# A graph layer's last scatters: one more group without a wait for the group ahead, and a first pair that waits for VectorE's rows only

### Which function is being tuned?

```python
aggr = jax.ops.segment_sum(edge_features, receivers_idx, num_segments=num_vertex)
collected = jnp.concatenate([vertex_features, aggr], axis=-1)
h = jax.nn.relu(collected @ W1 + b1)
h = jax.nn.relu(h @ W2 + b2)
x = _layernorm(x + (h @ W3 + b3), axis=-1)
```

### What was edited?

`CLOSE` moves one group forward, so that three groups (`NEAR`) scatter without waiting for the group ahead. The counts that this needs become ten instead of six: four of 512 columns, four of 1024 and two of 1536. The rows of `dst` that they read get a buffer of their own, of three loads instead of two, and no later load waits for the counts. One more turn of four steps is written out ahead of the first loop. A group's first two scatters wait for VectorE's rows (`y_done`) only, and the wait for ScalarE's rows (`y_part_done`) moves in front of the first scatter that reads them; the wait for the group ahead, where there is one, comes first.

```diff
@@ -93,7 +93,8 @@
     assert edge_tail == edge_lanes * TAIL_SUB and 0 < edge_lanes <= LANES
     CHUNKS = GROUPS * SUB + TAIL_SUB
     STEPS = FIRST_EDGE + GROUPS + 1
-    CLOSE = GROUPS - 1
+    CLOSE, NEAR = GROUPS - 2, 3
+    COUNTS = (NEAR - 1) * SUB + TAIL_SUB
 
     ZERO_SUB, CLEAR_RUNS = 2, 5
     CLEAR = LANES * ZERO_SUB * CLEAR_RUNS
@@ -137,7 +138,7 @@
 
 
 
-    loops = [(2 * RING, min(CLEARS, ADD0 - 2)),
+    loops = [(3 * RING, min(CLEARS, ADD0 - 2)),
              (ADD0 + RING, ADD_END - RING), (ADD_END + RING, PLAIN - RING),
              (FIRST_EDGE + 6, FIRST_EDGE + GROUPS - 3)]
 
@@ -218,8 +219,9 @@
         to_spare_all = sb("to_spare_all", [LANES, CHUNKS])
         below = sb("below", [LANES, CHUNKS])
         n_above = sb("n_above", [LANES, SUB])
-        written = sb("written", [LANES, SUB + TAIL_SUB, 2, STEP], BF16)
-        n_written = sb("n_written", [LANES, 2, SUB])
+        dst_near = sb("dst_near", [LANES, NEAR, STEP], INT32)
+        written = sb("written", [LANES, 2, NEAR, STEP], BF16)
+        n_written = sb("n_written", [LANES, NEAR, SUB])
         n_both = sb("n_both", [LANES, SUB])
         to_spare = sb("to_spare", [LANES, SUB])
         shift = sb("shift", [LANES, SUB])
@@ -270,7 +272,7 @@
         own_shift_done, own_known = sem("own_shift_done"), sem("own_known")
         n_above_done, out_spare_done, out_shift_done, out_known = (
             sem("n_above_done"), sem("out_spare_done"), sem("out_shift_done"), sem("out_known"))
-        written_loaded = [sem(f"written_loaded{n}") for n in range(2)]
+        near_loaded = [sem(f"near_loaded{n}") for n in range(NEAR)]
         n_written_done, n_both_done = sem("n_written_done"), sem("n_both_done")
         cleared = sem("cleared")
         added = sem("added")
@@ -377,9 +379,8 @@
                          dst[GROUPS * STEP:n_edges].rearrange("(p j) -> p j", j=TAIL_SUB)
                          ).then_inc(dst_loaded, 16)
             load_tile(Step(0, 2))
-            for n in range(2):
-                load_dst_row(dst_add[:, (CLOSE - 1 + n) % 2, :], written_loaded[n], CLOSE - 1 + n,
-                             STEP)
+            for n in range(NEAR):
+                load_dst_row(dst_near[:, n, :], near_loaded[n], CLOSE - 1 + n, STEP)
 
             sp.wait_ge(constants, 5)
 
@@ -407,8 +408,6 @@
                     last = gc == GROUPS
 
                     reached(sp, sums_done, ahead.count(plus=-2))
-                    if gc < 2:
-                        sp.wait_ge(n_written_done, SUB + TAIL_SUB)
                     load_dst_row(dst_add[:, gc % 2, :], dst_add_loaded[gc % 2], group,
                                  edge_tail if last else STEP)
                     load_edges(gc, group, edge_lanes if last else LANES, TAIL_SUB if last else SUB)
@@ -555,14 +554,16 @@
                         rows_of = out_at[:, f.slot(2)]
                     else:
                         rows_of = out_i[:, f.c * SUB:f.c * SUB + J]
-                    if J > act_norms(step):
-                        reached(pool, y_done, step.count(plus=1))
-                    reached(pool, y_part_done, step.count(plus=1))
                     if 1 <= f.c < CLOSE:
                         reached(pool, scattered[(step - 1).slot(RING)],
                                 (f - 1).turns(RING, 16 * SUB, 16 * SUB))
+                    if J > act_norms(step):
+                        reached(pool, y_done, step.count(plus=1))
                     apart()
                     for j in range(J):
+                        if j == J - act_norms(step):
+                            reached(pool, y_part_done, step.count(plus=1))
+                            apart()
                         nc.gpsimd.indirect_dma_start(
                             out=out[:, :], in_=y[0:P, step.c // 2 % 2, step.c % 2, j, :],
                             in_offset=None, out_offset=bass.IndirectOffsetOnAxis(
@@ -709,15 +710,14 @@
 
             def count_written(n):
 
-                group, j = (CLOSE, n) if n < SUB else (GROUPS, n - SUB)
-                P = LANES if n < SUB else edge_lanes
-                which = slice((CLOSE - 1) % 2, (CLOSE - 1) % 2 + 1) if n < SUB else slice(0, 2)
-                for m in range(2 if group == GROUPS else 1):
-                    dve.wait_ge(written_loaded[m], 16)
+                of = n // SUB
+                group, j, P = CLOSE + of, n % SUB, edge_lanes if of == NEAR - 1 else LANES
+                dve.wait_ge(near_loaded[of], 16)
+                reached(dve, n_written_done, n - 1)
                 nc.vector.tensor_scalar(
-                    written[0:P, n, 0:which.stop - which.start, :], dst_add[0:P, which, :],
+                    written[0:P, n % 2, 0:of + 1, :], dst_near[0:P, 0:of + 1, :],
                     dst_f[0:P, group * SUB + j:group * SUB + j + 1], None, ALU.is_equal, ALU.add,
-                    accum_out=n_written[0:P, group - CLOSE, j:j + 1]).then_inc(n_written_done, 1)
+                    accum_out=n_written[0:P, of, j:j + 1]).then_inc(n_written_done, 1)
 
             def mark_out_count(group, P, J):
                 if group.c < GROUPS:
@@ -739,7 +739,7 @@
                 reached(dve, out_spare_done, group.count(plus=1))
                 n = n_above
                 if group.c >= CLOSE:
-                    dve.wait_ge(n_written_done, SUB + TAIL_SUB)
+                    dve.wait_ge(n_written_done, COUNTS)
                     nc.vector.tensor_tensor(n_both[0:P, 0:J], n_above[0:P, 0:J],
                                             n_written[0:P, group.c - CLOSE, 0:J], ALU.add
                                             ).then_inc(n_both_done, 1)
@@ -884,7 +884,7 @@
                     mark_out_row(*out_group)
                 if exists(s + 1):
                     add_bias3(dve, nc.vector, s + 1)
-                if 2 <= s.c < 2 + SUB + TAIL_SUB:
+                if 2 <= s.c < 2 + COUNTS:
                     count_written(s.c - 2)
 
             run_slots(dve, slot)
```

### What does the profiler show before the change?

One profiled execution on the slowest core, in us unless ns is written; L12 is line 12 of the kernel. 1 busy time (PEld: TensorE's weight loads), 2 busy tenths in 40 slices (PEclk: granted clock), 3 DMA queues, 4 the chain that ended last, 5 costly groups with the idle time before them and its releaser, 6 DMA issues.

```text
span 1309.1 us, 25878 instructions
## 1 busy us (share of the span) xinstructions
PE 1273.5 (97%) x7662; PEld 1122.4 (86%) x7662; DVE 1162.1 (89%) x2552; ACT 980.3 (75%) x1703; POOL 512.5 (39%) x525
## 2 busy tenths in 40 slices
PE   6999999999999999999999999999999999999992
PEld 5888888888888888888888888888898888888882
DVE  4998888888888999999999999999988888888884
ACT  5878787878788878887888788878866656565652
POOL 0000000000000555655556556555422767666764
PEclk9999999999999999999999999999999999999997
DMA  8567766776664577687786776875634444444521
GB/s 298 168 243 254 282 239 242 247 281 241 242 213 177 169 219 234 203 240 213 208 253 203 218 239 197 240 216 162 199 99 154 120 123 138 132 139 133 143 81 55
DMA packets 94421, 257.12 MB, mean 196 GB/s; under 512 B 17190, under 2 KB 31136, under 8 KB 81996
## 3 DMA queue, kind: packets, MB, share of 16 engines
q1 hardware_dynamic: 63552, 207.69, 45.3%
q0 software_dynamic: 30816, 48.78, 16.8%
HBM read 116.85 MB, written 142.03 MB: 198 GB/s over the span
## 4 chain that ended last, share of the span: by engine, by line
PE 97%; DVE 1%; issue 1%; ACT 1%; POOL 0%; DMA 0%; ACTq 0%; POOLq 0%; DVEq 0%
PE z L933 57%; PE z L974 27%; PE xT L901 10%; PE xT L988 3%; POOL out_dram L566 0%; DMA xin<-in_x_dram 0%; DVE y L866 0%; DVE h_lo L679 0%; ACT h_hi L596 0%; DVE stats L871 0%; ACT x_hi L588 0%; ACT z L598 0%; DVE x_lo L671 0%; DVE mean_var L880 0%; ACT std L626 0%
## 5 line engine op out<-in xcount | busy, mean ns | idle before, releaser
L596 ACT ACTIVATE h_hi<-z,bias 128x512 fp32r<-128x512 f32 (+1 forms) x492 | 339.5, 690 | 198.2 <-PE z L933 191.2
L598 ACT ACTIVATE z<-z,bias 128x512 f32<-128x512 f32 (+1 forms) x492 | 324.3, 659 | 0.0
L679 DVE TENSOR_TENSOR h_lo<-z,h_hi 128x1024 fp32r<-128x1024 f32 (+1 forms) x246 | 296.8, 1207 | 3.6 <-ACT z L598 3.6
L671 DVE TENSOR_TENSOR x_lo<-xT,x_hi 128x1024 fp32r<-128x1024 f32 (+1 forms) x122 | 148.4, 1216 | 72.3 <-ACT x_hi L588 70.6
L524 POOL DMA_INDIRECT aggr_table<-sums,add_at x98 | 167.0, 1704 | 112.0 <-DMA aggr_table<-sums,add_at 70.3
L974 PE MATMUL z<-hi_w,h_hi 128*128 128x256 f32 (+1 forms) x980 | 198.7, 283 | 2.1 <-DVE y L866 2.1
L974 PE MATMUL z<-hi_w,h_lo 128*128 128x256 f32 (+1 forms) x980 | 196.5, 281 | 0.0
L974 PE MATMUL z<-lo_w,h_hi 128*128 128x256 f32 (+1 forms) x980 | 196.5, 282 | 0.0
L651 ACT ACTIVATE y<-y,minus_mean,rstd 128x256 f32<-128x256 f32 (+1 forms) x344 | 182.9, 595 | 1.9 <-DVE minus_mean L815 1.9
L871 DVE BATCH_NORM_STATS2 stats<-y 128x6 f32<-128x256 f32 (+1 forms) x490 | 172.2, 414 | 6.1
L974 PEld LDWEIGHTS z<-hi_w,h_hi 128*128 128x128 f32 (+1 forms) x980 | 159.0, 189 | 12.2 <-issue 2.2
(11 more groups left out here) (87 smaller groups left out, 2056.1 us busy)
## 6 DMA issues: line engine op xcount, KB each, us to landing
aggr_table<-zeros SPq DMA_DIRECT2D x40, 1280.0 KB, 9.8
out_dram<-y SPq DMA_DIRECT2D x48, 1024.0 KB, 4.0
xin<-in_x_dram SPq DMA_DIRECT2D x47, 1024.0 KB
dst_add<-in_dst_dram SPq DMA_DIRECT2D x50, 256.0 KB, 4.3
e_in<-in_edge_attr_dram SPq DMA_DIRECT2D x24, 512.0 KB, 5.1
x_edge<-xg SPq DMA_DIRECT2D x24, 512.0 KB, 5.9
xin<-x_edge SPq DMA_DIRECT2D x24, 512.0 KB, 5.0
xg<-in_x_dram,x_from POOLq DMA_INDIRECT x98
```

The costliest lines, as they stand in the source:

```text
L596: nc.scalar.activation(hi[:, step.slot(2), m, 0:N], z[:, m, 0:N], ACT.Relu, bias=bias[:, m:m + 1]).then_inc(high_done, 1)
L598: nc.scalar.activation(z[:, m, 0:N], z[:, m, 0:N], ACT.Relu, bias=bias[:, m:m + 1]).then_inc(relu_done, 1)
L671: nc.vector.tensor_tensor(lo[:, :, 0:N], xT[:, :, 0:N], hi[:, :, 0:N].bitcast(FP32), ALU.subtract).then_inc(x_split, 1)
L679: nc.vector.tensor_tensor(lo[:, step.slot(2), :, 0:N], kept[:, :, 0:N], hi[:, step.slot(2), :, 0:N].bitcast(FP32), ALU.subtract).then_inc( ...
```

### How fast was the old version?

| | before |
|---|---|
| median of 3 runs | 1310.94 us (1308.52 to 1311.26) |
| the profiled execution | 1310.86 us, span 1309.1 us |
| PE / DVE / ACT / POOL busy | 97% / 89% / 75% / 39% |
| chain that ended last | PE 97%, DVE 1%, issue 1%, ACT 1% |
| idle time of DVE before `x_lo` (L671, 122 times) | 72.3 us, of it 70.6 for ACT |

### Did it help?

Run time stayed within half a per cent, down by 0.2%.

| | before | after |
|---|---|---|
| median, 16 runs each | 1310.82 us | 1307.52 us |
| ratio of the times, with 95% interval | | 0.998 (0.9972 to 0.9987) |
| the profiled execution | 1310.86 us, span 1309.1 | 1306.28 us, span 1304.3 |
| PE / DVE / ACT / POOL busy | 97% / 89% / 75% / 39% | 97% / 90% / 75% / 40% |

By the ratio and its interval the kernel is faster by 0.13 to 0.28%, on the border of 0.2%; between the medians it is 3.30 us, or 0.25%. Executions of either kernel fall into two groups about 2.3 us apart (before 3 near 1308.47 and 13 near 1310.88, after 8 near 1306.47 and 8 near 1308.82), so a median also tells how many of each there were; within a group the change is worth 2.0 and 2.1 us.

What follows compares the result with a forecast made beforehand. The prediction took TensorE to bound nearly the whole run (97% of the span), with GpSimd's scatters setting the end. From 1310.94 us it took 2.37 us in the tail and added nothing for the counts: 1308.5 us, range 1306.7 to 1310.8.

Steps and rivals of the forecast that it cites:

- The mechanism: GpSimd's tail: without the landing wait the third-last group starts at 1284.77 instead of 1287.14, moving the end 2.37 us.
- The step that was off: VectorE's rows of the third-last group: begun at 1283.17, they take 0.73 us and are done at 1283.90.
- the sum: Whole run: 2.37 us saved in the tail, nothing on the path from the added counts near the start; 1308.5 us.
- The rival on the other side: VectorE near the start: added counts, together 6.4 us, reach TensorE in full, giving 1315.0 us; chance of slower 0.07.

Runs made afterwards that it cites:

- wait alone dropped: Against the kernel before: three groups scatter without waiting for the group ahead, all VectorE and ScalarE rows still awaited before the first scatter; 1309.19 us, ratio 0.9994.
- counts alone: Against the kernel before: all the change's counts, loads and written-out turn, scatters as before, landing and all rows awaited; 1309.38 us, ratio 1.0004.
- early first pair alone: Against the kernel before: a group's first two scatters wait for VectorE's rows alone, third-last group still awaits the landing; 1308.54 us, ratio 0.9993.

### Why was the prediction right in its direction and where a step was off?

**The main cause.** The change makes the kernel about 2.1 us faster, because GpSimd begins its last unbroken chain of scatters that much sooner. Measured from the third-last edge group's `y` sum on VectorE, the last scatter starts after 20.01 us in the kernel before and 17.94 us in the changed one, 2.07 us less, in a second session again 17.94. The forecast was 1308.5 us, with 2.4 us saved; the medians of the first session were 1310.82 and 1307.52 us, inside the range of 1306.7 to 1310.8. How near 1307.52 comes is in part luck: 3.30 us lie between these medians, and only about 2.1 of them belong to the change.

**The mechanism: right.** The argument was that the end moves with the start of the third-last group, as ten scatters follow from there without a pause, and that without the wait of 2.38 us for the landing ahead this group starts 0.87 us after VectorE's rows are done. It starts 5.57 us after its `y` instead of 7.70, and 0.87 us after VectorE's last row (1281.55 to 1282.42). That the distance came out the same to the digit is luck: from finished rows to the first scatter it is 0.86 to 0.99 us in the last groups of the six traces. The Trainium skill says in its page "Perfetto Trace Analysis", section "DMA Instruction — SWDGE (GPSIMD)", that the reported end of a DMA issued by GpSimd is the end of writing its descriptors, not of the transfer. The trace agrees: in the kernel before the fourth-last group's last scatter ended at 1284.76 in the trace, and the group that waited for its landing started 2.38 us later.

**Both halves are needed, and they don't add.** With the wait for the landing dropped and all rows still waited for, the tail shortens by 1.20 us and the third-last group waits for ScalarE's rows instead. With the landing still waited for and only a group's first two scatters released by VectorE's rows alone, it shortens by 1.27 us, since that landing comes sooner. Together they save 2.07 us and not 2.47: then VectorE's rows set the start, and no removed wait makes these come earlier.

**The step that was off: how long VectorE needs for the two rows.** The forecast took 0.73 us for them, from the trace before, and put the third-last group 2.37 us sooner. In the changed kernel these two rows took 0.96 us (0.97 in the second session), which takes 0.23 us from the gain; 2.13 us were measured at the group's start. About 0.06 us more is lost along the chain, where GpSimd idles 0.47 us instead of 0.30 ahead of the last group while another scatter takes 0.98 us instead of 1.08. What the forecast overlooked is that the rows run beside a scatter, and that moving the scatters forward moves them against the rows. In the changed kernel the two rows begin 0.46 us into a scatter, before the change 0.72 us into one. In the five traces in which they begin 0.45 to 0.63 us into a scatter they end 1.42 us after that scatter's start, whether that makes them 0.97, 0.96, 0.90 or 0.79 us long; begun at 0.72 they take 0.73. Why a row is held there no run shows.

**What the sum left out: the start of the run.** It took everything ahead of the tail as fixed. Yet in the trace before the third step's first layer starts at 28.20 us, in the changed one at 25.92; TensorE's granted clock was 0.50 (the level of 1.2 GHz) in the stretch from 19 to 22 us of the one and 1.00 (2.4 GHz) in the other, after an idle time of 2.68 us in both. Executions of either kernel fall into two groups about 2.3 us apart, and in all six traces taken a third step that starts at 27.8 us or later goes with the longer group, one at 26.5 us or earlier with the shorter. So about 1.2 of the 3.3 us between the first medians goes with how many executions have which start, and no run gives that to the change: over all sessions 34 of 60 executions of the kernel before were in the shorter group, and 14 of 27 of the changed one; with all of the change's loads and counts at the start and the scatters as before, the ratio was 1.0004 (0.9995 to 1.0013) and the trace had the late start (27.83 us, clock 0.57). With the whole change run in a second session the medians differed by 1.56 us, because most executions of the kernel before were then among the short ones.

**The rival on the other side: not borne out.** It held that the added counts on VectorE delay TensorE by up to 6.4 us. The counts of 1536 columns took 1.80 us, below the estimate of 1.91. They lengthen two of VectorE's steps from 9.34 to 9.87 and 9.79 us, the next takes 8.22, and TensorE waits in none of them. With all the counts and loads but the scatters as before, the ratio of 1.0004 (0.9995 to 1.0013) bounds their cost at 0.13%.

### What carries over to other kernels?

Where one engine issues the last work back to back, look for the first item of that chain: what brings its start forward brings the end forward by about as much, and an earlier release further down, where the engine never idles, brings nothing. Price two remedies for the same wait together, not one by one, as the next release (here VectorE's rows) caps their sum. A duration taken from the trace before may not hold where the change moves another engine's instructions against it. And where a change is worth 0.16% of a run, read it from a stretch that starts at an event the change doesn't touch; medians alone gave 3.3 us in one session and 1.6 in the next for a saving of 2.07.

### What did the runs show of the hardware that was not expected?

TensorE's granted clock can differ between executions at the same place of the program: after the same idle time of 2.68 us near the start it was 0.50 to 0.57 from 19 to 22 us in three of six traces and 1.00 in the other three, and the third step then began at 27.83 to 28.20 us against 25.82 to 26.48, 1.4 to 2.4 us later. The three late ones are the kernel before, the one with the wait alone dropped and the one with the counts alone; the three early ones are the one with the early first pair alone and both traces of the whole change. At the start of its work TensorE's rows of two 128x512 matmuls took about 1.05 us and later 0.63, as they do under 0.50 (1.2 GHz) and under 1.00 (2.4 GHz), although the granted clock reads 1.00 there. In the three late traces it had been at 0.63 for 1.1 us when the idle time began, in the early ones for 1.6, 2.0 and 2.1 us. Why it got there sooner in some executions stays open.

How long VectorE's two short rows (a normalization of 128x256 each) take goes with where in a GpSimd scatter they begin. These are the third-last group's, in us:

| kernel | scatter starts | rows start | into the scatter | they take | end, after the scatter's start |
|---|---|---|---|---|---|
| before | 1282.45 | 1283.17 | 0.72 | 0.73 | 1.45 |
| wait alone dropped | 1282.64 | 1283.27 | 0.63 | 0.79 | 1.42 |
| counts alone | 1281.89 | 1282.52 | 0.63 | 0.79 | 1.42 |
| early first pair alone | 1280.63 | 1281.15 | 0.52 | 0.90 | 1.42 |
| whole change | 1280.13 | 1280.59 | 0.46 | 0.96 | 1.42 |
| whole change, second session | 1280.05 | 1280.50 | 0.45 | 0.97 | 1.42 |

Each of these scatters is recorded with 0.98 or 0.99 us, so in five of six traces the rows end 0.43 or 0.44 us after the scatter's record. What holds them no run shows.
